# Three TensorE products into an unread bank, placed at the start of the expert stage

## What was changed

Inside the expert stage's step, after the register load and before the wait for the block's load, TensorE runs two extra products of 128 x 128 by 128 x 512 in float32 for block 0 and one for block 1. They read the identity and the shared weights `ws13`, both resident, and write `pS[3]`. Nothing reads that result, and no other instruction is moved.

```diff
             pe.wait_ge(S["gsh_done"], FC * NPRE)
             pe.wait_ge(S["z_done"], QT * NPRE)
 
+            def hold_clock(times):
+                for _ in range(times):
+                    pe.matmul(pS[3][:], ident[:], ws13[:, 0].rearrange("p n f -> p (n f)"), start=True, stop=True)
+
             number = [pe.alloc_register(f"expert{n}") for n in range(8)]
...
             def expert_step(tile_of):
                 if (a := tile_of(0)) is not None:
                     pe.reg_load(number[a.r8], erow[0:1, column(a.t):column(a.t) + 1])
+                    if a.t < 2:
+                        hold_clock(2 - a.t)
                     pe.wait_ge(loaded[a.r8], load_count(a.t))
                     wait(pe, S["xT_done"], a.t - 1)
                     for g in range(KC):
```

## What the kernel has to compute

```python
x = x + attn(_layernorm(x), Wq, Wv, q_norm_w, v_norm_w)      # linear attention with a running state
xf = _layernorm(x).reshape(T, D)
weights, indices = top_k(softmax(xf @ Wg), 4)
for e in range(E):                                           # at most C = 2048 pairs for one expert
    y = y.at[tok].add(swiglu(xf[tok], W1[e], W2[e], W3[e]) * w[:, None])
z = swiglu(xf, Ws1, Ws2, Ws3)                                # the shared branch, all tokens
return x + (y + z).reshape(B, S, D)
```

## Where the time went without the edit

| | us |
|---|---|
| time before, median of 3 runs (672.67 to 676.1) | 674.9 |
| the profiled execution's own time | 674.67 |
| its span in the profile | 672.9 |
| TensorE matmul busy | 589.8 (88%) |
| ScalarE busy | 370.7 (55%) |
| VectorE busy | 366.4 (54%) |
| GpSimd busy | 331.6 (49%) |

### One profiled run, no edit

One profiled execution on the slowest core, in us unless ns is written; L12 is line 12 of the kernel. 1 busy time (PEld: TensorE's weight loads), 2 busy tenths in 40 slices (PEclk: granted clock), 3 DMA queues, 4 the chain that ended last, 5 costly groups with the idle time before them and its releaser, 6 DMA issues.

```text
span 672.9 us, 17659 instructions
## 1 busy us (share of the span) xinstructions
PE 589.8 (88%) x4793; PEld 397.2 (59%) x4793; DVE 366.4 (54%) x1353; ACT 370.7 (55%) x1258; POOL 331.6 (49%) x367
## 2 busy tenths in 40 slices
PE   6899888888888898865488999999999999898996
PEld 2456455555555555532256887788888777553554
DVE  6789667766777666633352332333333332682786
ACT  3788666656666666423104655566666655463453
POOL 5011455544554444547502555555555555345993
PEclk7999888889988878876889999999999999998999
DMA  8993343234334333329215766666666555444998
GB/s 269 303 303 125 143 174 131 111 133 173 143 132 164 132 111 124 142 95 355 102 41 149 210 202 197 196 180 182 179 184 182 163 173 163 125 137 179 411 410 298
DMA packets 65085, 123.26 MB, mean 183 GB/s; under 512 B 9824, under 2 KB 44000, under 8 KB 64992
## 3 DMA queue, kind: packets, MB, share of 16 engines
q1 hardware_dynamic: 47824, 78.07, 36.9%
q0 software_dynamic: 13056, 39.86, 16.0%
q10 hardware_dynamic: 4112, 4.19, 1.8%
HBM read 58.49 MB, written 63.60 MB: 181 GB/s over the span
## 4 chain that ended last, share of the span: by engine, by line
PE 80%; issue 8%; DVE 5%; another core or an unknown queue 3%; ACT 2%; ACTq 1%; SPq 0%; DMA 0%; POOL 0%; DVEq 0%; POOLq 0%
PE pS L965 16%; PE pQV L830 10%; PE pS L981 9%; PE pS L743 7%; PE pS L797 6%; PE pO L890 6%; PE pO L871 2%; PE pQV L947 2%; PE pT L947 2%; PE pO L805 2%; PE pQV L759 2%; PE pT L776 2%; PE pO L759 2%; PE pT L787 2%
## 5 line engine op out<-in xcount | busy, mean ns | idle before, releaser
L499 POOL DMA_INDIRECT ys<-gsh,dst x144 | 138.1, 959 | 144.3 <-ACT gsh L666 104.4
L471 POOL DMA_INDIRECT xs<-xg,posi x128 | 123.9, 968 | 89.3 <-DVE xg L1213 58.0
L965 PE MATMUL pS<-w,after_a 128*128 x512 | 134.0, 384 | 3.9 <-ACT after_a L649 3.7
L965 PEld LDWEIGHTS pS<-w,after_a 128*128 128x128 f32 x512 | 87.2, 190 | 13.9 <-issue 6.1
L981 PE MATMUL pS<-w,after_a 128*128 x256 | 76.9, 382 | 0.0
L830 PE MATMUL pQV<-w 128*128 128x512 f32 x128 | 74.0, 708 | 0.5 <-ACT w L537 0.5
L1077 DVE TENSOR_TENSOR w<-pS,tri 128x512 f32<-128x512 f32 x96 | 64.9, 678 | 9.4 <-PE pS L797 9.2
L665 ACT CAST dst<-xg 128x1 int32 x128 | 24.6, 192 | 80.5 <-PE pS L981 48.8
L486 POOL TENSOR_SCALAR_AFFINE_SELECT w<-w 128x512 f32<-128x512 f32 x32 | 20.4, 636 | 85.1 <-ACT w L531 84.9
L666 ACT ACTIVATE gsh<-pS,xg 128x256 f32<-128x256 f32 x128 | 60.7, 475 | 0.2 <-issue 0.2
L1342 DVE COPY after_a<-pO 128x128 f32<-128x128 f32 x72 | 21.0, 292 | 71.1 <-PE pO L970 66.1
(11 more groups left out here) (222 smaller groups left out, 1136.3 us busy)
## 6 DMA issues: line engine op xcount, KB each, us to landing
xg<-xs SPq DMA_DIRECT2D x128, 160.0 KB
ys<-gsh SPq DMA_DIRECT2D x32, 512.0 KB
w<-ys SPq DMA_DIRECT2D x32, 512.0 KB, 15.1
w<-in_L_ffn_W ACTq DMA_DIRECT2D x1, 4096.0 KB
out<-xall SPq DMA_DIRECT2D x14, 256.0 KB, 6.4
xs<-padrow SPq DMA_DIRECT2D x32, 80.0 KB
xg<-xs SPq DMA_DIRECT2D x32, 80.0 KB
ys<-gsh,dst POOLq DMA_INDIRECT x144
```

What stands on the lines that cost most here:

```text
L471: pool.indirect_dma_start(out=xs, out_offset=bass.IndirectOffsetOnAxis(ap=posi[:, a.r8, k:k + 1], axis=0), in_=xr[:, a.r8, :], in_offset=N ...
L499: pool.indirect_dma_start(out=ys, out_offset=bass.IndirectOffsetOnAxis(ap=dst[:, j % 8:j % 8 + 1], axis=0), in_=y[:, j % 8, :], in_offset= ...
L965: last = pe.matmul(pS[a.b][:, 0:2 * F], xgT[:, a.b, k, :], w13_of(e, k), start=(k == 0), stop=(k == KC - 1))
```

## Measured

Change in run time: +0.39%.

The kernel takes 678.08 us in the median of 42 runs (674.66 to 686.57) against 675.81 us for the kernel before in 42 runs (670.85 to 681.62). The ratio is 1.0039 with a 95% interval of 1.0021 to 1.0057, so the change costs 2.6 us of 676, between 1.4 and 3.9 us. The ratio is taken over the fast executions of both kernels and isn't the quotient of the two medians, which is 1.0034, or 2.3 us. The profiled execution took 680.09 us, with a span of 677.9 us.

A forecast was written before the change was run, and what follows sets the result against it. TensorE, busy 98.31 of 100 us in the expert stage, was taken to lie on the path that sets the end. 1.7 plus 0.8 us gave +2.5, less 0.4 gave +2.1 on 674.9: 677.0 us, between 673.5 and 679.8.

The forecast's parts named there:

- No wait behind the filler: Before block 0: its load, issued seven microseconds earlier, has landed; the 1.16 us idle ends with VectorE's addition, leaving hardly a wait.
- The price of the first two: Ahead of block 0, after VectorE's addition and the register load: two products of about 0.87 us add 1.7 us nearly whole.
- The price of the third: Between the transposes of blocks 0 and 1: 0.87 us less 0.1 us of waiting on block 0's copy, so 0.8 us.
- Small stalls may swallow 0.4 us: Later in the expert stage: small stalls, 1.7 us in 100, may take back some 0.4 us of the +2.5 us.
- The rival of a lower clock at the filler: Filler falls in a stretch at clock 0.5, costs 5.2 us, time 680 us; strongest way to clearly slower, no chance given.
- no clock to win: At the gap and in the expert stage the granted clock is already 1.00, so the filler can gain nothing there.

## Looking back

### Why the prediction was right

**Main cause.** The filler, three products of 512 columns that nobody reads, is TensorE work on the path that sets the end. It adds 2.08 us between the last shared product and block 0's first multiplication, with the granted clock at 1.00 before, through and behind it in both kernels, and the kernel becomes 2.6 us slower (1.4 to 3.9 us, ratio 1.0039). The dose shows that the columns make the cost: with 12 full products instead of 3 the trace shows 9.80 us and the timing 6.8 us, with 24 it shows 20.10 us and the timing 17.0 us, and with 12 products of 32 weight columns by 16 moving columns the trace shows 0.61 us there and the timing none (ratio 0.9992, 0.9962 to 1.0022).

**The total: near, and in part by luck.** The forecast was 1.7 us for the two products ahead of block 0, 0.8 us for the third, and 0.4 us swallowed behind them: 2.1 us on 674.9 us, 677.0 us. The trace shows 1.79, 0.29 and nothing, 2.08 us, so two errors nearly cancel. The 678.08 us measured lie 1.1 us above the forecast, and 0.9 us of that is the kernel before, which took 675.81 us when it was timed with the change.

**No wait behind the filler: right.** The prediction took block 0's load as landed, since it was issued seven microseconds earlier and the idle ended with VectorE's addition. The idle of 1.16 us stayed as it was with the change, and the filler, which doesn't wait for the load, began at the same distance from the last shared product as block 0's transpose did before, 2.18 us: the load had held nothing up. When the two first products were put ahead of the wait and of the register load, the idle vanished, and block 0's first multiplication came 1.40 us sooner than with the change.

**The price of the first two: right.** 1.7 us "nearly whole" was forecast, and block 0's transpose came 1.79 us later. In the kernel with eight products in a row they start 0.87 us apart. The Trainium skill, page "TensorE: Matmul & The Clock Gate", section "Wait — 56ns, not 53.3ns?", gives 215.7 ns from start to start for 512 columns at the full clock. Four times that is 0.86 us, an estimate from the page's figure. The trace agrees with it, as if each of a float32 product's two records streamed the columns twice; no run here shows that it does.

**The price of the third: mis-sized.** It was put at 0.8 us, 0.87 less a wait of 0.1 us for ScalarE's copy. It cost 0.29 us (1.30 us from block 0's transpose to its first multiplication, 1.01 before). In the kernel with the first two products moved ahead of the wait it cost 0.28 us again. The step that failed was to read idle time off durations: 355.20 was taken as the end of block 1's transposes, and 355.30 as the next start. A pair of transposes is listed with 0.41 us, but where TensorE is kept fed the next work starts 0.22 us behind it. The two pairs therefore hold only 0.44 of the 1.01 us, and some 0.57 us were free, 0.28 us between the pairs and 0.29 us behind them. The trace's records, which the timelines shown leave out, say what the first part was: TensorE's register load for block 1 runs from 354.31 to 354.74, right up to block 1's transposes, and with the change it runs under the first filler product (357.11 to 357.54). The second part was mostly the wait for ScalarE's copy of block 0, which runs from 354.79 to 355.16. The filler of 0.86 us used both up, and only the rest was paid.

**"Small stalls may swallow 0.4 us": not seen.** From block 2 to block 12 the delay stayed at 2.0 to 2.1 us, and with 12 and 24 products it stayed at 9.7 to 9.8 and 19.8 to 20.0 us. Behind that, two executions of one kernel differ by more than 0.4 us, so there it can't be read.

**The rival of a lower clock at the filler (5.2 us, 680 us): not seen.** None of the four profiles with full products there shows it. But the prediction's "no clock to win" was too flat. In the execution with twelve narrow products the clock fell right behind the gap, and the first blocks lost 1.3 us by it. So the clock can be lost in this stretch. The page "TensorE: Matmul & The Clock Gate" of the Trainium skill says in its Part 1, the one on the clock gate, that the gate is set by how busy the engine has been recently; the fall in the trace, behind an idle of 1.15 us and a run of very short products, agrees with it. Even a saved loss of 1.3 us would not pay for 2.08 us of filler, and all three traces without filler in this gap keep the clock at 1.00 there. How often it is lost in the timed executions isn't known.

**What stays open.** With 12 and with 24 products the timed cost by the ratios is some 3 us under what the trace shows at the place (6.8 of 9.8, 17.0 of 20.1 us), and the intervals just exclude the full amount. By the medians the costs are 9.0 and 17.2 us, so with 12 products most of the gap may be scatter of seven runs. Whether a fixed amount comes back, a share or nothing can't be told: the step from 12 to 24 products, 10.2 us give or take 3.4, fits all three. No trace shows a return: at the last block the kernels with 12 and 24 products were 12.6 and 21.1 us late against one execution of before, and 10.3 and 18.8 us against the other. For the change itself the timed 2.6 us leave no sign of it.

### What to carry to other kernels

Filler that is meant to hold a clock belongs ahead of the wait it fills, not between the wait and the work: here three products behind the wait added 2.08 us, and with two of them moved ahead of it 0.68 us. Look first whether the granted clock falls in that gap at all; here it didn't, while in a wait of 8.5 us in the same kernel it fell to 0.50, and eight products there cost nothing that the timing resolves (ratio 0.997, 0.9934 to 1.0007). They won nothing that it resolves either, since TensorE's next wait was for VectorE again. To read how much idle a small gap holds, take start-to-start times from a place where the engine is fed without a break, not the listed durations.

### What the runs showed of the hardware

- In the one profile with twelve small products (32 x 16) behind an idle of 1.15 us they did not keep the clock: it went from 1.00 to a mean of 0.66 over the next 5 us. The three profiles with nothing there and the four with full products kept 1.00.
- Products in the long wait held the clock at 1.00 through 330 to 335 us, where it was 0.50 before, but behind the idle of 5.20 us that followed two products ran in 2.08 us, as slowly as they did at the low level in the kernel before (2.07 us at 0.50).
- Two executions of one kernel agree to 0.1 us over the first 14 blocks of the expert stage, and then lie between 0.7 us in one direction and 2.2 us in the other. Seven profiles put the start of the last shared product anywhere between 351.15 and 356.87 us with the same code ahead of it; the difference of two spans can't give a cost of 2 us, while the local stretch gives it to 0.1 us.
